# Scores in two parts, updates behind the next values, inner products first, and other release points for Pool's indirect transfers

## The edit

TensorE: the scores become two parts, of two tiles each, with the second half of the values between them; the first values of the next group follow the second part; the updates of a group move from the end of its step to the start of the next one, ahead of the next gate; the outputs begin with the products of masked scores and values, and those of queries and states come last. VectorE: the scaled queries are made in two halves, keys and queries ahead of the next group's scan, and the order of the rest of the step is adapted. GpSimd: the indirect transfers are released at other points of the step.

```diff
             def scatter_slot(b, s):
                 if b >= 2:
                     pool.wait_ge(scat[b % 2], 16 * 2 * TB * (b // 2))
-                pool.wait_ge(d_u, s)
+                pool.wait_ge(d_t, s)
                 scatter(b, 0, 3)
-                pool.wait_ge(d_o, s)
-                scatter(b, 3, 6)
-                pool.wait_ge(d_q, s + 1)
-                scatter(b, 6, 8)
+                pool.wait_ge(d_kp, s + 1)
+                scatter(b, 3, 5)
+                pool.wait_ge(d_v, 2 * s + 2)
+                scatter(b, 5, 7)
+                pool.wait_ge(d_v, 2 * s + 3)
+                scatter(b, 7, 8)
...
                 if b < LAST:
-                    pool.wait_ge(d_u, s)
-                    gather_back(b, 0, 3)
-                    pool.wait_ge(d_o, s)
-                    gather_back(b, 3, 6)
-                    pool.wait_ge(d_q, s + 1)
-                    gather_back(b, 6, 8)
+                    pool.wait_ge(d_t, s)
+                    gather_back(b, 0, 5)
+                    pool.wait_ge(d_kp, s + 1)
+                    gather_back(b, 5, 7)
+                    pool.wait_ge(d_v, 2 * s + 2)
+                    gather_back(b, 7, 8)
...
             softplus(0)
             decays(0)
+            values(0, 0)
             for s in range(NG):
                 head, turn, route, stats = (step_of(s, f) for f in (11, 12, 15, 14))
-                values(s, 0)
...
                 if routed(s + 2):
                     rows_in(s + 2, 1)
+                if s + 1 < NG:
+                    values(s + 1, 0)
...
-                nc.vector.scalar_tensor_tensor(qd[:, :], bank[6], float(HDK) ** -0.5, eq[:, :],
-                                               ALU.mult, ALU.mult).then_inc(d_qd, 1)
+                for part in range(2):
+                    t = slice(CAP * part, CAP * part + CAP)
+                    nc.vector.scalar_tensor_tensor(qd[:, t], bank[6][:, t], float(HDK) ** -0.5, eq[:, t],
+                                                   ALU.mult, ALU.mult).then_inc(d_qd, 1)
...
             for s in range(NG):
-                if s == 0:
-                    decayed_keys(0)
-                    decayed_queries(0)
                 if s >= 2:
                     states(s - 1)
+                if s == 1:
+                    states(0)
+                    top(0)
+                    decayed_keys(1)
                 if s + 1 < NG:
                     gate_in(s + 1)
-                if s == 0:
-                    top(0)
-                    masked(0)
-                    states(0)
-                if s == 1:
-                    decayed_keys(1)
-                    decayed_queries(1)
-                    top(1)
-                if s == 2:
-                    assign(0)
...
+                if s + 1 < NG and s >= 2:
+                    gate_log(s + 1)
+                if s != 1:
+                    decayed_keys(s)
+                decayed_queries(s)
+                if s < 2:
+                    gate_log(s + 1)
                 if s + 1 < NG:
-                    gate_log(s + 1)
                     scan(s + 1)
-                if s >= 2:
-                    decayed_keys(s)
+                if out_ is not None:
+                    residual(out_)
                 if s + 1 < NG:
                     distances(s + 1)
-                if s >= 2:
-                    decayed_queries(s)
+                if s == 1:
+                    top(1)
+                if s == 2:
+                    assign(0)
+                    assign(1)
+                if logit is not None:
+                    router(logit)
+                if head is not None:
+                    head_squares(head)
+                if stats is not None:
+                    row_stats(stats)
+                masked(s)
                 if s == 1:
                     room()
...
-            def scores(g):
-                pe.wait_ge(d_qd, g + 1)
-                if g >= 1:
-                    pe.wait_ge(d_ob, g)
+            def scores(g, part):
+                pe.wait_ge(d_qd, 2 * g + part + 1)
+                if part == 0:
+                    if g >= 1:
+                        pe.wait_ge(d_ob, g)
...
-                for j, h, c, lo in product(range(TB), range(NH), range(2), range(2)):
+                for j, h, c, lo in product((2 * part, 2 * part + 1), range(NH), range(2), range(2)):
...
             def outputs(g):
+                pe.wait_ge(d_am, g + 1)
+                for j in range(TB):
+                    for i in range(2):
+                        for c, h in ((0, i), (1, 3 - i), (1, 1 - i), (0, 2 + i)):
+                            s = slice(CH * c, CH * c + CH)
+                            mm(bank[h][half(c, h), HDV * j:HDV * j + HDV], am[s, h, j, :],
+                               vv[s, g % 2, j, HDV * h:HDV * h + HDV], j == 0, True)
                 pe.wait_ge(d_t, g + 1)
-                pe.wait_ge(d_am, g + 1)
...
-                            mm(bank[h][half(c, h), HDV * j:HDV * j + HDV], qd[r, t], tst[r, n, :],
-                               (c, h) not in opened, False)
-                            opened.add((c, h))
-                for j in range(TB):
-                    for i in range(2):
-                        for c, h in ((0, i), (1, 3 - i), (1, 1 - i), (0, 2 + i)):
-                            s = slice(CH * c, CH * c + CH)
-                            ins = mm(bank[h][half(c, h), HDV * j:HDV * j + HDV], am[s, h, j, :],
-                                     vv[s, g % 2, j, HDV * h:HDV * h + HDV], False, True)
+                            ins = mm(bank[h][half(c, h), HDV * j:HDV * j + HDV], qd[r, t], tst[r, n, :], False, True)
                 ins.then_inc(d_o, 1)
...
             gate(0)
+            values(0, 0)
             for s in range(NG):
-                values(s, 0)
+                if s >= 1:
+                    updates(s - 1)
                 if s + 1 < NG:
                     gate(s + 1)
                 if s >= 1:
                     outputs(s - 1)
-                if s < NG:
-                    keys(s)
-                    queries(s)
+                keys(s)
+                queries(s)
...
-                if s < NG:
-                    keys_t(s)
-                    values(s, 1)
-                    if s == 1:
-                        counts()
-                    if routed(s + 2):
-                        rows_t(s + 2, 0)
-                    scores(s)
-                    if routed(s + 2):
-                        rows_t(s + 2, 1)
-                    updates(s)
+                keys_t(s)
+                scores(s, 0)
+                values(s, 1)
+                if routed(s + 2):
+                    rows_t(s + 2, 0)
+                scores(s, 1)
+                if s + 1 < NG:
+                    values(s + 1, 0)
+                if s == 1:
+                    counts()
+                if routed(s + 2):
+                    rows_t(s + 2, 1)
+            updates(NG - 1)
             outputs(NG - 1)
```

More of the change, by code:

```diff
@@ L749, in decays @@
                 if g >= 1:
-                    act.wait_ge(d_qd, g)
+                    act.wait_ge(d_qd, 2 * g)
                 for half_, at in ((lo, dec), (hi, cum)):
@@ L1051, in masked @@
             def masked(g):
-                dve.wait_ge(d_s, g + 1)
+                dve.wait_ge(d_s, 2 * g + 2)
                 if g >= 1:
@@ L1107, in decayed_keys @@
                 if g >= 1:
-                    dve.wait_ge(d_s, g)
+                    dve.wait_ge(d_s, 2 * g)
                 nc.vector.tensor_tensor(kd[:, :], bank[5], ek[:, :], ALU.mult).then_inc(d_kd, 1)
@@ L1602, in keys_t @@
                 ins.then_inc(d_kp, 1)
-            def scores(g):
-                pe.wait_ge(d_qd, g + 1)
-                if g >= 1:
-                    pe.wait_ge(d_ob, g)
[L1608 to L1616, removed]
-                for j, h, c, lo in product(range(TB), range(NH), range(2), range(2)):
+            def scores(g, part):
[3 more added lines that the diff above has]
+                        pe.wait_ge(d_ob, g)
+                    turn, out_, route, logit = (step_of(g, f) for f in (12, 13, 15, 16))
+                    if turn is not None:
+                        pe.wait_ge(f_ont, 2 * turn + 2)
+                    if out_ is not None:
+                        pe.wait_ge(f_x1, 2 * out_ + 2)
+                    if route is not None:
+                        pe.wait_ge(f_xt2, 2 * route + 2)
+                    if logit is not None:
+                        pe.wait_ge(f_l8, logit + 1)
+                for j, h, c, lo in product((2 * part, 2 * part + 1), range(NH), range(2), range(2)):
                     lo = lo * CH // 2
@@ L1627, in updates @@
                 pe.wait_ge(d_kt, g + 1)
-                pe.wait_ge(d_qd, g + 1)
+                pe.wait_ge(d_qd, 2 * g + 2)
                 pe.wait_ge(d_vs, 2 * g + 2)
@@ L1642, in outputs @@
             def outputs(g):
+                pe.wait_ge(d_am, g + 1)
[5 more added lines that the diff above has]
```

(3 more changed lines are left out.)

## The program it belongs to

```python
def _gla(q, k, v, gk):
    def step(Smat, inp):
        qt, kt, vt, gt = inp
        Smat = Smat * jnp.exp(gt)[..., None] + kt[..., None] * vt[..., None, :]
        o = jnp.einsum('...k,...kv->...v', qt, Smat)
        return (Smat, o)
    S0 = jnp.zeros(q.shape[1:-1] + (q.shape[-1], v.shape[-1]), q.dtype)
    _, o = jax.lax.scan(step, S0, (q, k, v, gk))
    return o
...
tx, trunc, sorted_idx, mask = _transform(x, routing_mask, sel)
o_mem = _gla(q, k, v, gk)              # of the routed tokens, per memory
o_rout = _reconstruct(o_mem, ...)      # back to the tokens, weighted
o_sh = _gla(qs, ks, vs, gks)           # of all tokens, shared weights
o = o_rout + o_sh
o = o * rsqrt(mean(o * o, -1) + EPS) * norm_w * silu(x @ w_g)
return o.reshape(b, s0, DV) @ w_o
```

## The kernel as it stood

| | us |
|---|---|
| median of 3 runs | 857.25 (856.37 to 857.7) |
| the profiled execution, its own time | 860.47 |
| its span in the profile | 858.7 |
| TensorE busy in the span | 737.2 (86%) |
| VectorE busy | 382.5 (45%) |
| ScalarE busy | 317.5 (37%) |
| GpSimd busy | 239.5 (28%) |
| TensorE's share of the chain that ended last | 80% |
| mean granted clock of TensorE | 0.907 of full speed |

### Its profile

The page is one execution under the profiler, slowest core; times in us unless marked ns, Lnnn a source line. Parts: engine busy times, 40 slices in busy tenths (PEclk is TensorE's granted clock), DMA queues, the critical chain, the costliest instruction groups (busy, mean ns, idle before and its releaser), DMA issues.

```text
span 858.7 us, 22592 instructions
## 1 busy us (share of the span) xinstructions
PE 737.2 (86%) x9757; PEld 561.4 (65%) x9757; DVE 382.5 (45%) x1058; ACT 317.5 (37%) x659; POOL 239.5 (28%) x324
## 2 busy tenths in 40 slices
PE   3998898999999999989999866434499999999994
PEld 3875665677777788877888656423247667766683
DVE  7517854543448667665776635577001001100111
ACT  2654433534336456454664414420041231123100
POOL 5210054454454130312123030000624332211222
PEclk9999988998889999999999966655599999999998
DMA  7930133243344443534344413700552454231212
GB/s 246 407 115 2 52 111 105 100 141 111 111 148 135 128 150 117 181 112 137 95 132 144 140 39 98 248 3 7 148 168 48 132 142 121 30 101 19 25 20 29
DMA packets 75437, 96.61 MB, mean 113 GB/s; under 512 B 11321, under 2 KB 67041, under 8 KB 74186
## 3 DMA queue, kind: packets, MB, share of 16 engines
q1 hardware_dynamic: 62506, 69.78, 24.8%
q0 software_dynamic: 12288, 25.12, 12.2%
q10 hardware_dynamic: 544, 0.27, 0.1%
HBM read 53.78 MB, written 41.55 MB: 111 GB/s over the span
## 4 chain that ended last, share of the span: by engine, by line
PE 80%; DVE 8%; issue 5%; ACT 4%; another core or an unknown queue 1%; DMA 1%; POOL 0%; DVEq 0%; POOLq 0%
PE bank L1546 48%; PE attn L1546 21%; PE bank L1504 4%; PE bank L1594 2%; PE bank L1601 1%; ACT arena L907 1%; PE attn L1861 1%; PE attn L1493 1%; DVE gs L1426 1%; DVE gs L1421 1%; PE attn L1686 1%; PE attn L1710 1%; DMA arena<-in_L_attn_x_dram 1%; DVE st L936 0%
## 5 line engine op out<-in xcount | busy, mean ns | idle before, releaser
L1546 PE MATMUL bank<-xT,arena 128*128 128x256 f32 (+1 forms) x480 | 135.7, 430 | 0.7 <-ACT lg L662 0.7
L1546 PE MATMUL bank<-arena,xT 128*128 128x256 f32 (+1 forms) x448 | 134.5, 448 | 1.2 <-issue 1.2
L428 POOL DMA_INDIRECT big<-o_m,gidx x64 | 68.0, 1063 | 187.0 <-PE bank L1546 137.7
L1546 PE MATMUL attn<-arena 32*32 32x64 f32 (+3 forms) x5824 | 95.8, 221 | 21.4 <-issue 16.8
L1546 PEld LDWEIGHTS attn<-arena 32*32 32x32 f32 (+2 forms) x5824 | 79.9, 119 | 45.9 <-issue 36.1
L1546 PEld LDWEIGHTS bank<-xT,arena 128*128 128x128 f32 x480 | 90.8, 193 | 29.1 <-issue 17.4
L1546 PEld LDWEIGHTS bank<-arena,xT 128*128 128x128 f32 x448 | 89.5, 208 | 30.1 <-issue 18.3
L421 POOL DMA_INDIRECT x_c<-big,sidx x64 | 68.5, 1070 | 133.6 <-PE bank L1546 93.9
L1473 DVE TENSOR_TENSOR arena<-bank,b2b 128x256 f32<-128x256 f32 x32 | 13.6, 425 | 205.5 <-PE bank L1546 205.5
L500 POOL DMA_INDIRECT out_dram<-arena,idxs x32 | 49.7, 1552 | 131.2 <-DVE arena L1480 117.4
L487 POOL DMA_INDIRECT arena<-x_p,idxs x32 | 32.2, 1006 | 133.2 <-DVE idxs L1435 94.6
(11 more groups left out here) (244 smaller groups left out, 1066.1 us busy)
## 6 DMA issues: line engine op xcount, KB each, us to landing
x_c<-zeros SPq DMA_DIRECT2D x8, 1024.0 KB, 12.4
xT<-x_c SPq DMA_DIRECT2D x16, 512.0 KB
o_m<-arena SPq DMA_DIRECT2D x16, 512.0 KB
xT<-in_L_ffn_W_dram SPq DMA_DIRECT2D x8, 1024.0 KB, 9.4
gs<-in_L_ffn_W_dram SPq DMA_DIRECT2D x8, 1024.0 KB, 8.2
arena<-in_L_attn_x_dram SPq DMA_DIRECT2D x8, 512.0 KB, 7.4
xT<-in_L_attn_x_dram SPq DMA_DIRECT2D x8, 512.0 KB
out_dram<-xT SPq DMA_DIRECT2D x8, 512.0 KB, 5.3
```

The lines of the kernel that those rows point to most:

```text
L428: nc.gpsimd.indirect_dma_start(og[:, b % 2, k, j, :], None, o_m[b], bass.IndirectOffsetOnAxis(gidx[:, k, t:t + 1], 0), bounds_check=MROWS ...
L1546: return nc.tensor.matmul(out_, l, r, start=a, stop=z, skip_group_check=True)
```

## Measured

New time over old: 1.0763, so slower.

The changed kernel takes 921.66 us (median of 10 runs, 916.03 to 926.77) where the kernel before took 855.78 us beside it: a ratio of 1.0763, 95% interval 1.072 to 1.0805. It is slower by 66 us.

What follows compares the result with a forecast made beforehand. The prediction took TensorE to bound the attention loop and summed -13 us (stalls) - 7 us (clock) + 4 us (new waits) = -16 us, to 841 us, between 828 and 853; faster 0.82.

Steps and rivals of the forecast that it cites:

- That TensorE bounds the loop: Attention loop, 66 to 470 us: TensorE is busy 377.72 of 404 us; largest idle times, 21.8 us, end in issue.
- The step that failed: Attention loop: cutting the run of some 180 narrow products gives back 60% of 21.8 us of stalls, 13 us.
- The clock: Attention loop: products stretched after stalls at a lowered granted clock show perhaps 12 us; 60%, 7 us, comes back.
- The new waits for states, queries and the router's copies: Attention loop: outputs need states, scores follow queries and router's copies sooner; charged 24 steps x 0.15 = 4 us.
- The strongest way to the other side: Attention loop: stalls only move to outputs and updates, each step waits some 0.3 us, 7 us more: 864 us; slower 0.13.

## Review

### Why the prediction was wrong

The main cause of the 66 us: while GpSimd (Pool) executes an indirect transfer, TensorE gets its instructions slowly, and the new order of TensorE's and VectorE's work puts more narrow products (of at most 64 columns) beside the transfers. With the 128 scatters and gathers of the loop replaced by memsets, the new order took 816.26 us and the old one 815.89 us: in themselves the two orders cost the same. The transfers cost the old order about 35 us (850.75 with them) and the new one about 100 us (its ratio of 1.0763 makes 916 us of the 850.75). In the changed kernel 85 of the 86 issue stalls of the loop, 36.5 us of them, fall while Pool executes a transfer or within 1 us behind it, which together is 41% of the loop's time. The loss lies in the scores, with 32.5 us more busy time and 24.9 us more idle time before them, and in the values, which are busy 15.4 us longer; other groups gain some.

Why the order matters. In one step with gathers TensorE issued 47 products at full rate beside Pool's transfers and then 17 in about 3 us, near 0.18 us each. A product of 256 columns takes 0.24 us anyway (eight in 1.89 us), so by this rate a wide run should lose little; a narrow product takes 0.011 us, so a narrow run loses nearly all its speed. This is worked out from the rates and was not tested apart. Wide products are not always spared: with all eight transfers released behind the scores, stalls of 0.35 to 0.53 us stand among the 256-column gate products, too, where these follow the bursts.

The old order had one long wide run: in a step with gathers, keys, queries, some router work and values filled 8.9 us between outputs and scores, and the five transfers released by the outputs and the queries were over 0.8 us before the 128 scores, which took 1.46 us. The change cut the narrow run by putting values between its parts, and that took the values out of this wide run. The scores now follow the transposed keys at once, with Pool still at work: the first 64 scores of a step took 3.7 us instead of 0.8, and the eight value products behind them 3.78 us instead of 1.99, at a granted clock of 0.50 after the thin issue. With the old release points put back, the same happens to the outputs. In the old order values and gate (3.6 us) stood between updates and outputs, and the first three transfers were over at 426.09 us, before the outputs began at 426.18; in the new order only the gate (1.9 us) stands there, and three transfers that took 4.2 us reached into the outputs.

Point by point:

- That TensorE bounds the loop, and that its issue stalls are the largest loss there: right before the change, with 26.7 of 35.2 us of idle time. After it they are still the largest part, 36.4 of 61.1 us, but the waits for VectorE and ScalarE grew as well.
- The step that failed: all stalls were put down to the length of the narrow run, some 180 products in a row, and so cutting the run was to give 13 us back. The runs show two kinds of stall in its place. In the kernel before, 34 of the 44 stalls in the loop, 15.1 of 26.7 us, fall while Pool executes a transfer or within 1 us behind it (45% of the loop's time), and of these the change made 85, 36.5 us. The other ten, 11.6 us, are what the prediction described: with the transfers out and the long run kept, 12 stalls stayed, 12.2 us in all, and cutting the run brought them down to one of 1.2 us. But the time did not fall by it, since the two orders take the same time without transfers.
- The clock: its lowered stretches were taken as a consequence of the stalls, 7 us to be won. The link fits the rows and the sign was wrong: more stalls, and over the loop the granted clock went from 0.95 to 0.92. Without transfers it was 0.98 to 0.99 in either order. The eight products behind the updates that the prediction calls the gate (2.81, 3.78 and 1.99 us) are the next group's values, which came first there in the kernel before; the reading of the clock does not hang on the name.
- The new waits for states, queries and the router's copies, priced at 4 us: about right where no transfers disturb, and too low with them. TensorE's waits for VectorE and ScalarE sum to 15.4 us in the new order and 10.6 in the old one without transfers, but in the loop of the changed kernel to 23.2 us, where the kernel before had 8.6.
- The new release points were given no price at all. Alone, in the old order, they cost 100 us (950.25 us against 850.75); in the new order, putting the old ones back gave 913.2 us, ratio 1.0737 against 1.0763, no clear difference.
- The strongest way to the other side was that the stalls only move to the outputs and the updates, for 864 us. It had the direction. It took the number of stalls as given, while on the attn banks it doubled from 36 to 72, and the place was wrong: 29.1 us of the changed kernel's issue stalls stand in the scores.

The rows had a hint, though not a clean one. In the kernel before, Pool was busy 5.45 of 52 us in the loop's first stretch and 66.70 of 142 us in the second, and the granted clock was 0.97 and then 0.89. In the third stretch it was busy 55.00 of 210 us at a clock of 0.99, so Pool's share alone does not tell the loss; what lies beside its transfers does. The prediction read the clock from these rows and did not ask about Pool.

What is not settled: which resource TensorE's issue and Pool's transfers share. With every index out of range, so that Pool worked and 16.5 MB less moved, the kernel still took 918.15 us; but the packets of the queue stayed in number. The Trainium skill, "Runtime: NRT & Kernel Launch", section "Instruction fetch mechanics", says that instructions come in 16 KiB blocks by an engine's own DMA queue, and that the cost is mostly hidden. The page of the profile agrees on the size (77 packets, 1.26 MB on an instruction queue; that it is TensorE's is inferred from its 65 bytes for each of TensorE's 2 x 9757 instructions). Hidden the cost is not in the long narrow run: each of the 12 stalls that stayed in the old order without transfers ends 2.2 to 2.8 us after such a packet starts, a stretch that holds about a tenth of the time. The bursts beside Pool's transfers are not waits for such packets: with all eight transfers released behind the scores they run from 441.56 to 450.72 us, and between 440.35 and 451.95 us no packet moves on that queue. The Trainium skill's "DMA: Bandwidth & Descriptors", section "SWDGE vs HWDGE vs iDMA", says that for transfers issued by GpSimd a program on it computes the descriptors and writes them to rings in SBUF. That fits a loss without moved rows, but no row here shows the rings.

### What to carry to other kernels

Before cutting a run of narrow matmuls into parts, look at what the wide runs beside it are covering: an engine "off the path" that issues indirect transfers can set the pace of TensorE. Read GpSimd's timeline against TensorE's. The old order suggests releasing such transfers where their whole Pool time (here about 1.3 us each) fits beside wide products; no placing tried here made the kernel faster, so this advice is not tested. Moving the release alone is not a small edit: in the old order the new points made it 11% slower, and in the new order one release behind the scores took 991.49 us where the old points took 913.2 (16% and 7% above the kernel before).

### What the runs showed of the hardware

While Pool executes indirect transfers, and up to 1 us behind, narrow matmuls are issued in bursts of about 4 per 0.75 us (sometimes 1.4 us), mostly once some 39 to 49 have gone at full rate. It stays so with all rows out of range (918.15 us). Leaving the loop's transfers out gains 35 us in the old order, with ordinary loads and stores of the loop and 128 memsets on Pool still there, and leaves no burst of this kind. What stays are single stalls of up to 2.0 us in the long narrow run, which end 2.2 to 2.8 us after a 16 KiB packet starts on an instruction queue: 12 of 12 in the old order. A burst counts as busy for 0.3 to 0.4 us, so starved issue raises TensorE's busy time: with the lower clock behind the bursts it went from 410.76 to 448.92 us over the loop for the same products.
